# First-pass maxima over two banks and one bank in turn, and the last two value rounds at the change of heads

## The chip, the core and the metric

The kernel runs on one core of a Trainium2 chip. The time is device microseconds of one launch, the median of several runs. The core's engines run side by side and meet only at semaphores: TensorE (PE, with its weight loads shown apart as PEld), VectorE (DVE), ScalarE (ACT), GpSimd (POOL) and SyncE (SP), which here issues all DMAs.

## What is computed

Four graph layers over 2708 nodes with 128 features, each followed by a residual and a layer norm. Nearly all the time is in layer 2, an attention with 128 heads of depth 8:

```python
q = (x @ Wq.T).reshape(d, n, h)          # d = 128 heads, n = 2708 nodes, h = 8
k = (x @ Wk.T).reshape(d, n, h)
v = (x @ Wv.T).reshape(d, n, h)
a = jnp.einsum('dnh,dmh->dnm', q, k) * scale
a = a + spatial_encoding + edge_encoding  # both are the 0/1 matrix adj
a = jax.nn.softmax(a, axis=2)
out = jnp.einsum('dnm,dmh->dnh', a, v)
out = out.reshape(n, h * d)
return out @ Wo.T
```

Each head thus needs a 2708 by 2708 softmax, whose row maximum must be known before the exponentials.

## The kernel before

The queries are cut into four wide blocks of 512 (`MAIN`: 4 tiles of 128 rows) and two narrow blocks of 330 (`REST`: 3 tiles of 110 rows). Within a block all 128 heads follow one another. One head of one block is called a step here: 4 x 128 = 512 wide steps and 2 x 128 = 256 narrow ones. The loop body of every engine (`two_heads`) holds two steps, so every second step ends with a branch.

A step does two things at once.

- **First pass, for the head two steps ahead.** TensorE makes raw scores, queries by keys, in chunks of 452 keys (`score`, L766). A tile of query rows has 6 chunks, so a wide step has 24 and a narrow one 18. Chunk c goes to PSUM bank `c % 3` of `psP`. VectorE adds the matrix and takes the row maximum of each chunk (`largest`, L1244), one instruction per chunk, followed by a short read of its accumulator. When a chunk is consumed the semaphore `taken` goes up, and the score that is to fill the same bank waits for it: chunk c waits for the maximum of chunk c - 3. After the last chunk `whole_max` (L1251) joins the partial maxima, POOL cuts the result in three bf16 parts, and VectorE turns them (`turn_maxima`, L1256).
- **Second pass, for the present head,** in 11 units of 256 keys (`unit`). In an even unit ScalarE first writes the matrix into two banks of `psS` (the seed, L971), and TensorE adds two logit matmuls to it (L771). An odd unit has no seed: TensorE makes one plain logit half, which VectorE adds the matrix to (`add`, L1261), then transposes a piece of the matrix into the other half (L793) and adds a logit matmul to it. ScalarE takes the exponential of the unit (L993). Two pairs of banks alternate, so a unit waits for the exponential two units back. Every four key tiles make a value round (`values`, L803) that sums into the one bank `psO`; there are six rounds (0 to 5), and the last has half-width pieces. After round 5 ScalarE takes the sums out of `psO` (`keep_sums`, L981).

The order on each engine is written out by hand. TensorE's `two_heads` (L822) does for each unit: the unit, one score, the value rounds that stand there, the other scores of the unit. `spread` deals the chunks to the units: in a wide step units 0 to 10 get chunks 0-2, 3-4, 5-6, 7-8, 9-10, 11-13, 14-15, 16-17, 18-19, 20-21, 22-23; in a narrow one 0-1, 2-3, 4, 5-6, 7-8, 9, 10-11, 12-13, 14, 15-16, 17. In a wide step rounds 0 to 3 stand in units 3, 5, 7, 9, and rounds 4 and 5 in units 0 and 1 of the next step (`old_rounds`, L325). In a narrow step rounds 4 and 5 both stand in unit 1 of the next step, rounds 0 and 1 in unit 5, rounds 2 and 3 in unit 9. VectorE's `two_heads` (L1281) puts the add of an odd unit ahead of a chunk whose number it works out from `spread`.

TensorE takes its instructions strictly in order, so a score that waits for its bank holds up the units and value rounds that stand behind it.

Of the kernel before, what the change touches and what calls it, by code (L numbers as in the profile page):

```python
# [60 lines left out]
def chunk(c):  # L61
    return min(CW, N - c * CW)


def program(nc, x, adj, w0, b0, w1, att_src, att_dst, wq, wk, wv, wo, w3, b3, ident_in, out):
    ctx = ExitStack()
    with ctx:
# [54 lines left out]
        part_max = sb("part_max", [P, 2, BT, NC])  # L122
# [194 lines left out]
        def add_at(u):  # L317

            return 3 * (u // 2) + 2

        def chunks_of(s):

            return [(s, c) for c in range(s.kind.chunks)] if s else []

        def old_rounds(s, u):  # L325

            if s.kind is MAIN:
                return range(ROUNDS - 2 + u, ROUNDS - 1 + u) if u < 2 else ()
            return range(ROUNDS - 2, ROUNDS) if u == 1 else ()

        def rounds_at(s, u):

            if s.kind is MAIN:
                return range((u - 3) // 2, (u - 1) // 2) if u >= 3 and u % 2 else ()
            return range((u - 5) // 2, (u - 1) // 2) if u in (5, 9) else ()

        def spread(n, u):
# [276 lines left out]
        def _(pe):  # L614
# [207 lines left out]
            def two_heads(before, now, then, after):  # L822
                freed = [0]
                for turn, (s, n2) in enumerate(zip(now, then)):
                    jobs = chunks_of(n2)
                    pe.wait_ge(kq_exp_in[s.j], 64)
                    pe.sem_inc(kq_exp_in[s.j], -64)
                    pe.wait_ge(max_in[s.j], 16)
                    pe.sem_inc(max_in[s.j], -16)
                    for u in range(UNITS):  # L830
                        unit(s, u, turn)
                        here = jobs[spread(len(jobs), u):spread(len(jobs), u + 1)]
                        for n, c in here[0:1]:
# [8 lines left out]
                        for n, c in here[1:]:  # L842
                            score(n, c, freed)
                    before = s
                if freed[0]:
# [256 lines left out]
        def _(dve):  # L1102
# [133 lines left out]

            def largest(s, c, n, fresh_rows=False):
                t, cc = divmod(c, NC)
                r, w = s.kind.rt, chunk(cc)
# [23 lines left out]

            def first_maxima(s0, s1):
                n = 0
                for c in range(s0.kind.chunks):
                    n += 1
                    largest(s0, c, n, True)
                whole_max(s0)
                for c in range(s1.kind.chunks):  # L1270
                    n += 1
                    largest(s1, c, n)
                    if c == 2:
                        turn_maxima(s0, 1)
# [6 lines left out]
            def two_heads(before, now, then, after):  # L1281
                n = made = 0
                for turn, (s, n1, n2) in enumerate(((now[0], now[1], then[0]), (now[1], *then))):
                    jobs = chunks_of(n2)
                    adds = {u: max(0, spread(len(jobs), u) - 1) for u in range(1, UNITS, 2)}
                    for x in range(len(jobs) + 1):
                        for u in adds:
                            if adds[u] == x:
                                add(s, u, turn)
                        if n1 and x == min(3, len(jobs)):  # L1290
                            made += 1
                            turn_maxima(n1, made)
                        if x < len(jobs):
                            n += 1
                            largest(*jobs[x], n, after and jobs[x][0] is then[0])
                            if x == len(jobs) - 1:
                                whole_max(n2)
                if n:
                    dve.sem_inc(scored, -n)
# [65 lines left out]
```

## Time and profile before

| | |
|---|---|
| Median of 3 runs | 15069.62 us (15068.06 to 15079.09) |
| The profiled execution's own time | 15066.75 us, its span 15065.0 us |
| TensorE matmul busy | 13629.3 us (90%) |
| VectorE busy | 12765.1 us (85%) |
| ScalarE busy | 12307.6 us (82%) |
| GpSimd busy | 941.5 us (6%) |
| Mean granted TensorE clock | 0.973 of full speed |

The span is the stretch from the first to the last instruction; what lies around it is 1.75 us. No engine is busy all the time, and the three large ones are within eight points of one another, so the shares do not say which one sets the time. In the timeline a row gives the start of an instruction, its duration, the engine and source line, what it writes and reads, and in brackets how long the engine had been idle before it and which engine and line released it. Matmuls are pipelined: the start of the next one says more than the modelled end.

### The profile page before, as it was taken

The page shows a single profiled execution, that of the slowest core. Times are in us where ns is not written, and L with a number is a line of the kernel's source. Part 1 is how long each engine was busy: PE and PEld are TensorE (multiplying, and loading weights), DVE is VectorE, ACT ScalarE, POOL GpSimd, SP SyncE. Part 2 cuts the span into 40 slices and gives each one's busy share as a digit, 9 for nine tenths or more (in the row PEclk, how much of TensorE's full clock was granted, in tenths as well). Part 3 has the DMA queues.
Part 4 walks back from the last instruction along what each step waited for, and adds up shares of the span by engine and source line. Part 5 has one row for each costly group of instructions (what it writes and reads, how often), then busy time and mean ns, then how long its engine had stood idle before and what let it go on. Part 6 is the DMA issues. An engine that isn't in the chain of part 4 may idle for free. (4 is left out here: it accounts for less than half of the span.)

```text
span 15065.0 us, 289243 instructions
## 1 busy us (share of the span) xinstructions
PE 13629.3 (90%) x87962; PEld 5845.0 (39%) x87962; DVE 12765.1 (85%) x39829; ACT 12307.6 (82%) x14309; POOL 941.5 (6%) x4629
## 2 busy tenths in 40 slices
PE   5779999998999998999999899999989999899987
PEld 3323333333333333333333333333344444444445
DVE  3778888888888888888888788888878988888875
ACT  1468888888888888888888788888878888888871
POOL 0000000000000000000000000000000000000000
PEclk8989999999999999999999999999999999999997
DMA  6352333332222222222222222222233333333345
GB/s 241 107 141 60 63 61 60 63 61 81 57 56 58 56 56 82 56 58 56 56 58 56 81 57 56 58 56 56 58 80 75 75 74 79 80 75 73 75 99 172
DMA packets 1347747, 1137.92 MB, mean 76 GB/s; under 512 B 875197, under 2 KB 1180245, under 8 KB 1336806
## 3 DMA queue, kind: packets, MB, share of 16 engines
q1 hardware_dynamic: 1347638, 1136.60, 29.7%
q8 instruction: 52, 0.85, 0.0%
q14 instruction: 57, 0.47, 0.0%
HBM read 1011.68 MB, written 135.90 MB: 76 GB/s over the span
## 5 line engine op out<-in xcount | busy, mean ns | idle before, releaser
L1244 DVE CUSTOM_DVE_ANT_0 arena<-psP,arena 128x452 f32<-128x452 f32 (+3 forms) x16896 | 9977.5, 621 | 1455.1 <-PE psP L766 1332.2
L993 ACT ACTIVATE arena<-psS 128x1024 f32<-128x1024 f32 (+1 forms) x8448 | 7538.9, 916 | 878.6 <-PE psS L771 596.7
L771 PE MATMUL psS<-arena 75*128 75x512 bf16 (+1 forms) x16896 | 5291.9, 357 | 893.0 <-ACT psS L971 523.2
L766 PE MATMUL psP<-arena 72*128 72x452 bf16 (+1 forms) x16893 | 5403.5, 362 | 90.2 <-DVE part_max L1244 55.7
L971 ACT ACTIVATE psS<-arena 128x1024 f32<-128x1024 f32 (+1 forms) x4608 | 4271.3, 927 | 295.3 <-DMA arena<-adj_t 149.1
L803 PE MATMUL psO<-arena 128*32 128x512 f32 (+4 forms) x36864 | 4030.6, 525 | 0.8 <-ACT arena L993 0.8
L766 PEld LDWEIGHTS psP<-arena 72*128 72x128 bf16 (+1 forms) x16893 | 1703.0, 106 | 3939.4 <-DVE part_max L1244 2728.3
L1261 DVE TENSOR_TENSOR psS<-psS,arena 128x512 f32<-128x512 f32 (+1 forms) x3840 | 2424.5, 631 | 255.2 <-PE psS L771 254.8
L771 PEld LDWEIGHTS psS<-arena 75*128 75x128 bf16 x16896 | 1556.5, 99 | 2321.1 <-ACT psS L971 976.7
L793 PE MATMUL psS<-ident,arena 128*128 128x128 f32 (+1 forms) x14080 | 2122.6, 269 | 0.0
L793 PEld LDWEIGHTS psS<-ident,arena 128*128 128x128 f32 (+1 forms) x14080 | 1777.4, 141 | 441.5 <-issue 7.7
L803 PEld LDWEIGHTS psO<-arena 128*32 128x32 f32 x36864 | 807.2, 108 | 1703.6 <-issue 1479.9
L1244 DVE DVE_READ_ACCUMULATOR2_ANT part_max<- 128x1 f32 (+1 forms) x16896 | 1392.8, 82 | 0.0
L981 ACT ACTIVATE arena<-psO 128x512 f32<-128x512 f32 (+1 forms) x768 | 415.2, 541 | 654.9 <-ACTq L980 654.9
L1065 POOL COPY arena<-arena 128x168 f32<-128x168 f32 x768 | 248.0, 323 | 9363.9 <-DMA arena<-v_tiles 9363.8
L1071 POOL CAST cut_parts<-neg_max 128x4 bf16<-128x4 f32 x768 | 142.9, 186 | 3256.9 <-DVE neg_max L1251 3256.9
L908 ACT ACTIVATE arena<-psS 128x512 f32<-128x512 f32 (+1 forms) x132 | 73.7, 561 | 283.2 <-PE psS L647 233.7
L1139 DVE COPY arena<-psS 128x512 f32<-128x512 f32 (+1 forms) x132 | 85.4, 647 | 257.0 <-PE psS L647 212.1
L635 PE MATMUL psO<-arena 128*128 128x512 f32 (+2 forms) x528 | 259.8, 579 | 30.3 <-ACT arena L908 29.4
L647 PE MATMUL psS<-ident,arena 128*128 128x128 f32 (+1 forms) x968 | 150.5, 280 | 67.9 <-DMA arena<-in_adj 64.4
L647 PEld LDWEIGHTS psS<-ident,arena 128*128 128x128 f32 (+1 forms) x968 | 124.2, 144 | 178.8 <-issue 166.8
L944 ACT ACTIVATE arena<-arena,as_col 128x1354 f32<-128x1354 f32 x44 | 62.7, 1424 | 131.5 <-PE psP L723 131.5
(113 smaller groups left out, 2786.4 us busy)
## 6 DMA issues: line engine op xcount, KB each, us to landing
arena<-k_parts SPq DMA_DIRECT2D x1536, 380.8 KB
arena<-in_adj SPq DMA_DIRECT2D x30, 2708.0 KB, 12.4
arena<-q_parts SPq DMA_DIRECT2D x3072, 24.0 KB
arena<-v_tiles SPq DMA_DIRECT2D x768, 88.0 KB, 3.0
arena<-in_adj SPq DMA_DIRECT2D x39, 1354.0 KB, 8.8
arena<-att_out SPq DMA_DIRECT2D x84, 576.0 KB, 7.4
att_out<-arena SPq DMA_DIRECT2D x2048, 18.0 KB
arena<-q_parts SPq DMA_DIRECT2D x1536, 15.5 KB
```

What stands on the lines that cost most here:

```text
L635: pe.matmul(psO[:, 0:w], z_or_y(L)[0:r, c, :], aT[0:r, gc % 4, 0:w], start=(c == 0), stop=False, skip_group_check=True).then_inc(g["mm"], 1)
L647: mm = pe.transpose(psS[0:r, gc % 4, t * P:(t + 1) * P], big[:, b % 2, t, c * P:c * P + r], ident[:, :])
L766: pe.matmul(psP[0:r, c % 3, 0:w], q_max[s.j][0:KQ, t * P:t * P + r], k_max[s.j][0:KQ, cc * CW:cc * CW + w], start=True, stop=True).then_in ...
L771: return pe.matmul(psS[:, pair(s.j, u) + x, 0:kind.w].rearrange("p (t n) -> p t n", t=kind.nt), k_exp[s.j][0:KQ + 3, c * P:(c + 1) * P], q ...
L793: pe.matmul(psS[:, pair(s.j, u), t * r:(t + 1) * r], adj_natural[0:r, t, u // 2, :], ident[0:r, 0:r], start=(t == 0), stop=False, is_trans ...
L803: mm = pe.matmul(psO[32 * g:32 * g + 32, n0:n1], vpad[s.j][:, c, :], probs[:, c // 2, c % 2, n0:n1], start=(rnd == 0), stop=last, skip_gro ...
L971: act.activation(psS[:, slot:slot + 2, 0:w], adj_turned[:, seed_at(u):seed_at(u) + 2, 0:w], ACT.Copy)\
L981: act.activation(obuf[s.j][:, 0:s.kind.w], psO[:, 0:s.kind.w], ACT.Copy).then_inc(o_kept, 1)
L993: act.activation(probs[:, u, :, 0:w], psS[:, slot:slot + 2, 0:w], ACT.Exp, scale=2.0)\
L1065: pool.tensor_copy(vpad[s.j][:, 0:T - 1, 0:HD], vraw[s.j][:, 0:T - 1, :])
L1244: dve.tensor_tensor_reduce(junk[0:r, c % 3, 0:w], psP[0:r, c % 3, 0:w], adj_rows[0:r, t, cc * CW:cc * CW + w], 1.0, LOWEST, ALU.add, ALU.m ...
L1261: dve.tensor_tensor(psS[:, bank, 0:w], psS[:, bank, 0:w], adj_turned[:, add_at(u), 0:w], ALU.add)\
```

## The change

Three things change, for all 768 steps or for the wide ones.

- **Pairs and singles.** `largest` takes chunks 0 and 1, 3 and 4, and so on of the three banks in one instruction (two banks, 904 columns), and chunk 2, 5, ... alone (one bank). Each step has a third fewer maxima instructions: 16 in place of 24 in a wide step, 12 in place of 18 in a narrow one. A tile has four partial maxima in place of six. `taken` goes up once per group. On TensorE the first chunk of a pair waits until the whole pair before it is consumed, the second chunk does not wait, and the single waits for the single before it.
- **Adds.** VectorE's adds stand ahead of the first group whose first chunk is not below the number from `spread`. So in wide steps the adds of units 5 and 9 come one chunk later than before, and in narrow steps the adds of units 1 and 3 do.
- **Value rounds of wide steps.** Round 4 moves from unit 0 of the next step to unit 10 of its own, and round 5 from unit 1 to unit 0 of the next step, behind a wait for the head's last exponential. In unit 0 two scores in place of one stand ahead of the round. In narrow steps the rounds stay.

The diff, cut to its core:

```diff
+        def groups_of(s):
+            return [(c, 2 if c % 3 == 0 else 1) for c in range(s.kind.chunks) if c % 3 != 1] if s else []
...
-        def old_rounds(s, u):
+        def old_rounds(before, u):
+            if before.kind is MAIN:
+                return (ROUNDS - 1,) if u == 0 else ()
+            return (ROUNDS - 2, ROUNDS - 1) if u == 1 else ()
...
             if s.kind is MAIN:
-                return range((u - 3) // 2, (u - 1) // 2) if u >= 3 and u % 2 else ()
+                return {3: (0,), 5: (1,), 7: (2,), 9: (3,), 10: (4,)}.get(u, ())
...
                 if c == 2:
                     pe.wait_ge(part_done, s.number)
-                else:
+                elif c % 3 != 1:
                     freed[0] += 1
                     pe.wait_ge(taken, freed[0])
...
+                        early = 2 if u == 0 and s.kind is MAIN else 1
-                        for n, c in here[0:1]:
+                        for n, c in here[0:early]:
                             score(n, c, freed)
                         if before:
-                            for rnd in old_rounds(s, u):
+                            for rnd in old_rounds(before, u):
+                                if u == 0:
+                                    pe.wait_ge(exp_done[before.j], UNITS)
                                 values(before, rnd)
...
                         for rnd in rounds_at(s, u):
+                            if u == UNITS - 1:
+                                pe.wait_ge(exp_done[s.j], UNITS - 1)
                             values(s, rnd)
...
-                dve.tensor_tensor_reduce(junk[0:r, c % 3, 0:w], psP[0:r, c % 3, 0:w], adj_rows[0:r, t, cc * CW:cc * CW + w],
-                                         1.0, LOWEST, ALU.add, ALU.max, part_max[0:r, s.j, t, cc:cc + 1])\
+                if c % 3 == 0:
+                    rows = adj_rows[0:r, t, cc * CW:(cc + 2) * CW].rearrange("p (a n) -> p a n", a=2)
+                    dve.tensor_tensor_reduce(junk[0:r, 0:2, :], psP[0:r, 0:2, 0:CW], rows,
+                                             1.0, LOWEST, ALU.add, ALU.max, best).then_inc(taken, 1)
+                    return
```

On TensorE, from unit 10 of a wide step to unit 1 of the next, this stood in a row before (L771 is a logit, L766 a score, L803 a value round, L793 the transposes of an odd unit):

```order
L771 MATMUL psS<-arena 128x512 x2
L766 MATMUL psP<-arena 128x452
L766 MATMUL psP<-arena 128x448
L771 MATMUL psS<-arena 128x512 x2
L766 MATMUL psP<-arena 128x452
L803 MATMUL psO<-arena 32x512 x4
L766 MATMUL psP<-arena 128x452 x2
L771 MATMUL psS<-arena 128x512
L793 MATMUL psS<-ident,arena 128x128 x4
L771 MATMUL psS<-arena 128x512
L766 MATMUL psP<-arena 128x452
L803 MATMUL psO<-arena 32x256 x4
```

And this stands there now (the lines are four further on):

```order
L775 MATMUL psS<-arena 128x512 x2
L770 MATMUL psP<-arena 128x452
L807 MATMUL psO<-arena 32x512 x4
L770 MATMUL psP<-arena 128x448
L775 MATMUL psS<-arena 128x512 x2
L770 MATMUL psP<-arena 128x452 x2
L807 MATMUL psO<-arena 32x256 x4
L770 MATMUL psP<-arena 128x452
L775 MATMUL psS<-arena 128x512
L797 MATMUL psS<-ident,arena 128x128 x4
L775 MATMUL psS<-arena 128x512
L770 MATMUL psP<-arena 128x452 x2
```

The full round went ahead of the last score of unit 10, the half-width round went from unit 1 into unit 0, and the last score of the step is now behind a value round.

On VectorE, at the change of heads of a wide step, from the joined maximum (L1251) on, this stood before (ISA with psP is the maximum of a chunk, ISA with part_max alone the read of its accumulator):

```order
L1251 TENSOR_REDUCE neg_max<-part_max 128x4
L1244 ISA arena,part_max<-psP,arena 128x452
L1244 ISA part_max 128x1
L1244 ISA arena,part_max<-psP,arena 128x452
L1244 ISA part_max 128x1
L1261 TENSOR_TENSOR psS<-psS,arena 128x512
L1244 ISA arena,part_max<-psP,arena 128x452
L1244 ISA part_max 128x1
L1256 STREAM_TRANSPOSE cut_turned<-cut_parts 128x32
L1244 ISA arena,part_max<-psP,arena 128x452
```

And now:

```order
L1268 TENSOR_REDUCE neg_max<-part_max 128x4
L1257 ISA arena,part_max<-psP,arena 128x904
L1257 ISA part_max 128x1
L1278 TENSOR_TENSOR psS<-psS,arena 128x512
L1261 ISA arena,part_max<-psP,arena 128x452
L1261 ISA part_max 128x1
L1273 STREAM_TRANSPOSE cut_turned<-cut_parts 128x32
L1257 ISA arena,part_max<-psP,arena 128x904
```

Chunks 0 and 1 became one instruction ahead of the add of unit 1, and chunk 3 became the first half of a pair.

On VectorE, at the same place of a narrow step, this stood before:

```order
L1251 TENSOR_REDUCE neg_max<-part_max 110x3
L1244 ISA arena,part_max<-psP,arena 110x452
L1244 ISA part_max 110x1
L1261 TENSOR_TENSOR psS<-psS,arena 128x330
L1244 ISA arena,part_max<-psP,arena 110x452
L1244 ISA part_max 110x1
L1244 ISA arena,part_max<-psP,arena 110x452
L1244 ISA part_max 110x1
L1256 STREAM_TRANSPOSE cut_turned<-cut_parts 128x32
L1244 ISA arena,part_max<-psP,arena 110x452
L1244 ISA part_max 110x1
L1261 TENSOR_TENSOR psS<-psS,arena 128x330
```

And now:

```order
L1268 TENSOR_REDUCE neg_max<-part_max 110x3
L1257 ISA arena,part_max<-psP,arena 110x904
L1257 ISA part_max 110x1
L1278 TENSOR_TENSOR psS<-psS,arena 128x330
L1261 ISA arena,part_max<-psP,arena 110x452
L1261 ISA part_max 110x1
L1273 STREAM_TRANSPOSE cut_turned<-cut_parts 128x32
L1257 ISA arena,part_max<-psP,arena 110x904
L1257 ISA part_max 110x1
L1278 TENSOR_TENSOR psS<-psS,arena 128x330
```

Each add that stood between the two chunks of a pair went behind the pair.

## Rows read from the trace of the kernel before

**Rows 1.** The top of the page.

```profile
span 15065.0 us, 289243 instructions
```

**Rows 2.** The page's costliest group: count, busy us, mean ns, idle before, releaser.

```profile
L1244 DVE CUSTOM_DVE_ANT_0 arena<-psP,arena 128x452 f32<-128x452 f32 (+3 forms) x16896 | 9977.5, 621 | 1455.1 <-PE psP L766 1332.2
```

**Rows 3.** Line 981 alone, 118 wide steps, and its engine's idle time before it.

```profile
L981 ACT ACTIVATE arena<-psO x118: 597/597/597, 6109.9 to 8384.0; 128x512 f32<-128x512 f32 x118
...
  ACTq L980: 145.8, 118
```

**Rows 4.** Line 981 alone, 51 narrow steps: first and last start.

```profile
L981 ACT ACTIVATE arena<-psO x51: 427/428/430, 13700.2 to 14389.2; 128x330 f32<-128x330 f32 x51
```

**Rows 5.** Timeline of TensorE, units 0 to 3 of a wide step.

```profile
6514.03 0.60 PE L771 MATMUL psS<-arena 75*128 75x512 bf16 x2 [0.61 <-ACT psS L971]
...
6515.76 0.56 PE L766 MATMUL psP<-arena 72*128 72x452 bf16 x2
6516.15 0.38 PE L771 MATMUL psS<-arena 75*128 75x512 bf16 x1
...
6517.03 0.35 PE L766 MATMUL psP<-arena 72*128 72x452 bf16 x1
6517.31 0.64 PE L803 MATMUL psO<-arena 128*32 128x256 f32 x8
...
6518.08 0.60 PE L771 MATMUL psS<-arena 75*128 75x512 bf16 x2
6518.52 0.54 PE L766 MATMUL psP<-arena 72*128 72x448 bf16 x2
6519.69 0.39 PE L771 MATMUL psS<-arena 75*128 75x512 bf16 x1 [0.63 <-ACT arena L993]
```

**Rows 6.** Timeline of VectorE, the same step and the change of heads after it.

```profile
6516.16 0.63 DVE L1244 CUSTOM_DVE_ANT_0 arena<-psP,arena 128x452 f32<-128x452 f32 x1 [0.66 <-PE psP L766]
...
6516.71 0.70 DVE L1261 TENSOR_TENSOR psS<-psS,arena 128x512 f32<-128x512 f32 x1
6517.31 0.62 DVE L1244 CUSTOM_DVE_ANT_0 arena<-psP,arena 128x452 f32<-128x452 f32 x1
...
6517.99 0.59 DVE L1244 CUSTOM_DVE_ANT_0 arena<-psP,arena 128x452 f32<-128x452 f32 x1
...
6533.26 0.62 DVE L1244 CUSTOM_DVE_ANT_0 arena<-psP,arena 128x448 f32<-128x448 f32 x1
...
6533.92 0.18 DVE L1251 TENSOR_REDUCE neg_max<-part_max 128x4 f32<-128x24 f32 x1
6534.74 0.63 DVE L1244 CUSTOM_DVE_ANT_0 arena<-psP,arena 128x452 f32<-128x452 f32 x1 [0.64 <-PE psP L766]
```

**Rows 7.** Timeline of the weight loads, the score of chunk 6 in that step.

```profile
6518.64 0.10 PEld L766 LDWEIGHTS psP<-arena 72*128 72x128 bf16 x1 [0.23 <-DVE part_max L1244]
```

**Rows 8.** Timeline of TensorE, units 6, 7 and 9 of a narrow step.

```profile
13222.06 0.45 PE L771 MATMUL psS<-arena 75*128 75x330 bf16 x2
13222.35 0.55 PE L766 MATMUL psP<-arena 72*110 72x452 bf16 x2
13222.73 0.30 PE L771 MATMUL psS<-arena 75*128 75x330 bf16 x1
...
13223.30 0.55 PE L766 MATMUL psP<-arena 72*110 72x452 bf16 x2
...
13225.58 1.32 PE L803 MATMUL psO<-arena 128*32 128x330 f32 x16
13226.83 0.40 PE L766 MATMUL psP<-arena 72*110 72x452 bf16 x1
```

**Rows 9.** Timeline of VectorE beside it: chunk 10, the add of unit 7, chunk 11.

```profile
13222.74 0.63 DVE L1244 CUSTOM_DVE_ANT_0 arena<-psP,arena 110x452 f32<-110x452 f32 x1 [0.48 <-PE psP L766]
...
13223.30 0.50 DVE L1261 TENSOR_TENSOR psS<-psS,arena 128x330 f32<-128x330 f32 x1
13223.71 0.61 DVE L1244 CUSTOM_DVE_ANT_0 arena<-psP,arena 110x448 f32<-110x448 f32 x1
```

More of the change, by code:

```diff
@@ L121, in program @@
         as_col = sb("as_col", [P, 2, T])
-        part_max = sb("part_max", [P, 2, BT, NC])
+        part_max = sb("part_max", [P, 2, BT, 4])
         neg_max = sb("neg_max", [P, BT])
@@ L319, in add_at @@
             return 3 * (u // 2) + 2
+        def groups_of(s):
+            return [(c, 2 if c % 3 == 0 else 1) for c in range(s.kind.chunks) if c % 3 != 1] if s else []
         def chunks_of(s):
             return [(s, c) for c in range(s.kind.chunks)] if s else []
-        def old_rounds(s, u):
-            if s.kind is MAIN:
-                return range(ROUNDS - 2 + u, ROUNDS - 1 + u) if u < 2 else ()
-            return range(ROUNDS - 2, ROUNDS) if u == 1 else ()
+        def old_rounds(before, u):
+            if before.kind is MAIN:
+                return (ROUNDS - 1,) if u == 0 else ()
+            return (ROUNDS - 2, ROUNDS - 1) if u == 1 else ()
         def rounds_at(s, u):
             if s.kind is MAIN:
-                return range((u - 3) // 2, (u - 1) // 2) if u >= 3 and u % 2 else ()
+                return {3: (0,), 5: (1,), 7: (2,), 9: (3,), 10: (4,)}.get(u, ())
             return range((u - 5) // 2, (u - 1) // 2) if u in (5, 9) else ()
@@ L840, in two_heads @@
                         for rnd in rounds_at(s, u):
+                            if u == UNITS - 1:
+                                pe.wait_ge(exp_done[s.j], UNITS - 1)
                             values(s, rnd)
-                        for n, c in here[1:]:
+                        for n, c in here[early:]:
                             score(n, c, freed)
@@ L1238, in largest @@
                 t, cc = divmod(c, NC)
-                r, w = s.kind.rt, chunk(cc)
+                r = s.kind.rt
+                col = 2 * (cc // 3) + cc % 3 // 2
+                best = part_max[0:r, s.j, t, col:col + 1]
                 if fresh_rows and cc == 0:
@@ L1243, in largest @@
                 dve.wait_ge(scored, n)
-                dve.tensor_tensor_reduce(junk[0:r, c % 3, 0:w], psP[0:r, c % 3, 0:w], adj_rows[0:r, t, cc * CW:cc * CW + w],
-                                         1.0, LOWEST, ALU.add, ALU.max, part_max[0:r, s.j, t, cc:cc + 1])\
+                if c % 3 == 0:
[3 more added lines that the diff above has]
+                    return
+                w = chunk(cc)
+                dve.tensor_tensor_reduce(junk[0:r, 2, 0:w], psP[0:r, 2, 0:w], adj_rows[0:r, t, cc * CW:cc * CW + w],
+                                         1.0, LOWEST, ALU.add, ALU.max, best)\
                     .then_inc(part_done if c == s.kind.chunks - 1 else taken, 1)
@@ L1265, in first_maxima @@
                 n = 0
-                for c in range(s0.kind.chunks):
-                    n += 1
+                for c, banks in groups_of(s0):
+                    n += banks
                     largest(s0, c, n, True)
                 whole_max(s0)
-                for c in range(s1.kind.chunks):
-                    n += 1
+                for c, banks in groups_of(s1):
+                    n += banks
                     largest(s1, c, n)
@@ L1283, in two_heads @@
                 for turn, (s, n1, n2) in enumerate(((now[0], now[1], then[0]), (now[1], *then))):
-                    jobs = chunks_of(n2)
-                    adds = {u: max(0, spread(len(jobs), u) - 1) for u in range(1, UNITS, 2)}
-                    for x in range(len(jobs) + 1):
+                    jobs = groups_of(n2)
+                    total = n2.kind.chunks if n2 else 0
+                    adds = {u: max(0, spread(total, u) - 1) for u in range(1, UNITS, 2)}
+                    done = -1
+                    for c, banks in [*jobs, (total, 0)]:
                         for u in adds:
-                            if adds[u] == x:
+                            if done < adds[u] <= c:
                                 add(s, u, turn)
-                        if n1 and x == min(3, len(jobs)):
+                        if n1 and done < min(3, total) <= c:
                             made += 1
                             turn_maxima(n1, made)
[L1293 to L1296, printed above, removed]
+                        done = c
+                        if banks:
+                            n += banks
+                            largest(n2, c, n, after and n2 is then[0])
+                            if c == total - 1:
                                 whole_max(n2)
```

## The prediction, made before the changed kernel was run

> **What bounds the kernel now.** I read the page first, then the two steps in the timeline, engine by engine, and last line 981 alone, which runs once per step and so measures the step. A wide step takes (8384.0 - 6109.9) / 117 = 19.44 us [rows 3], a narrow one (14389.2 - 13700.2) / 50 = 13.78 us [rows 4]. 512 of the one and 256 of the other are 13.5 of the 15.07 ms [rows 1], so a tenth of a microsecond per step is worth 77 us in all.
>
> In a wide step no engine is full; TensorE comes nearest. It stops twice, both times at the change of heads and both times for ScalarE. In unit 3, two scores take 0.39 us (6515.76 to 6516.15), so those begun at 6518.52 are through at 6518.91, but the next logit starts at 6519.69: 0.78 us lost [rows 5]. In unit 0 the printed wait is 0.61 where that one reads 0.63, so some 0.76 us are lost there. Together they are 1.54 us. The stop in unit 3 comes from line 981, before which ScalarE idles 145.8 / 118 = 1.24 us in every wide step [rows 3]: it waits for round 5, which stands in unit 1, and behind it the exponential of unit 1 is late, for which unit 3 waits.
>
> VectorE is not the bound: the reader is to see its waits for scores, 0.66 us at one place [rows 6], 1332 us in all [rows 2]. Nor does it hold TensorE much. A score that waits for its bank starts 0.06 us after the maximum ends (6517.99 + 0.59, then 6518.64 [rows 6, 7]), and with three banks that are freed one by one it seldom waits long.
>
> **The rounds that move.** Nothing is added to TensorE's work. Round 4 takes 1.00 us (6514.03 to 6515.76 less 0.44 for two logits, 6518.08 to 6518.52, and 0.29 for a score ahead of a round, 6517.03 to 6517.31), round 5 takes 0.57 us (6517.31 to 6518.08 less a score of 0.20) [rows 5]. Round 4 now fills unit 10 while ScalarE writes the seed of unit 0, and 1.00 is more than the 0.76 lost there. Round 5 now stands some 0.9 us behind the logits of unit 0, where line 981 came 4.1 us behind them (6109.9 + 21 x 19.437 = 6518.1 [rows 3], against 6514.03 [rows 5]). So line 981 no longer waits, ScalarE gains 1.24 us, and the 0.78 us of unit 3 are covered. I take both old stops as gone: **-1.54 us per wide step**. The new waits, for the last exponentials, I put at nothing: ScalarE has 1.24 us in hand; if that cover were gone they would cost what the stops cost now.
>
> **The price of a pair.** No row shows a maximum over two banks. A column costs 1.04 ns: adds of 512 and 330 columns are 0.60 and 0.41 us from start to next start (6516.71 to 6517.31 [rows 6]; 13223.30 to 13223.71 [rows 9]). A single takes 0.55 us to the next start (6516.16 to 6516.71 [rows 6]), so a pair takes 0.55 + 452 x 1.04 ns = 1.02 us, and releases its banks 0.63 + 0.47 + 0.06 = 1.16 us after its start, where a single does so after 0.68. The ends are 0.94 us (904 columns and no fixed part) and 1.09 us (two singles, nothing saved). I take 1.02, which is the row's slope carried on. The saving on VectorE, 0.08 us per pair, lies on an engine that waits, and I cost it at nothing.
>
> **What the pairs hold up.** TensorE is in order, so a score that waits for two banks holds up all behind it. A maximum starts 0.40 us after its last score (6515.76 + 0.40 = 6516.16 [rows 5, 6]). In a wide step two scores come too soon:
> - Score 15 follows score 13 by one score, two logits and score 14, which is 0.20 + 0.44 + 0.20 = 0.84 us of work. Pair 12-13 starts 0.40 after score 13 and releases 1.16 later. TensorE stops for 1.56 - 0.84 = 0.72 us.
> - Score 6 waits for pair 3-4. From the plain logit of unit 1 VectorE needs 0.40, the add 0.60, single 2 and the turning 0.68 (6517.31 to 6517.99 [rows 6]) and the pair 1.16, or 2.84 us. TensorE needs 0.88 (6516.15 to 6517.03), two scores 0.39, two logits 0.44 and score 5 0.20, or 1.91 us. It stops for 0.93 us.
>
> These 1.65 us take the place of 1.54: +0.11. There is a third thing, in every second step, where the loop ends. VectorE starts its next maximum 1.48 us after the last one of the step (6533.26 to 6534.74 [rows 6]); now that costs nothing, since TensorE waits for ScalarE there. With round 4 ahead of it, the last score stands only 0.20 us ahead of the logits of unit 0. So its maximum starts 0.20 us after these logits, pair 0-1 at 1.68 and ends at 2.70. The add of unit 1 could start at 0.44 + 0.39 + 0.09 + 0.57 + 0.20 + 0.40 = 2.09. It is 0.61 us late, all of which reaches score 6: 0.30 us per step on average. Sum for a wide step: 0.11 + 0.30 = 0.41 us, **x 512 = 210 us**.
>
> A narrow step has nothing to win, as its rounds stay. Its pairs are cut across units. With 0.29 us for two logits, 0.19 per score, 0.57 from the plain logit of an odd unit to its first score [rows 8] and 0.39 from score to maximum (13222.35 to 13222.74 [rows 8, 9]), the stops are:
> - Score 12 behind pair 9-10, and score 6 behind pair 3-4: 0.39 + 1.16 - (0.19 + 0.19 + 0.57) = 0.60 us each.
> - Score 0 behind pair 15-16: 1.55 - (0.19 + 0.29 + 0.19 + 0.29) = 0.59.
> - Scores 14 and 8 behind a single that follows pair and add: the single starts 0.39 + 1.02 + 0.41 = 1.82 after the pair's last score and releases at 2.50; TensorE is there at 1.55 + 0.38 + 0.29 = 2.22. 0.28 each.
> - Score 15 behind pair 12-13: 1.82 + 0.55 + 1.16 = 3.53 less 2.50 + 0.19 + 0.57 = 3.26, or 0.27; score 9 behind pair 6-7, whose second score comes at 2.03: 2.03 + 0.39 + 1.16 - 3.26 = 0.32.
>
> That is 2.94 us. TensorE's work is 6 x 0.29 + 5 x 0.57 + 18 x 0.19 + 2 x 1.25 for two rounds (13225.58 to 13226.83 [rows 8]) + 0.94 for one and a half + 3 x 0.09 ahead of rounds = 11.72 us, so it stops 13.78 - 11.72 = 2.06 us now. The difference is 0.88; the loop's end I put at the same 0.30. 1.18 us **x 256 = 302 us**.
>
> Sum: +512 us on the profiled execution's 15066.75, or 15580 us. The median of the runs shown is 2.9 us above that execution, which is nothing here.
>
> **The rivals.**
> - *VectorE's saving is what counts.* If its queue set the pace, 8 x 512 + 6 x 256 = 5632 pairs would give 5632 x 0.08 = 450 us: 14615 us. For it stands that the maxima are the costliest group [rows 2], against it that VectorE waits in both steps [rows 6, 9]. Chance 0.10. A rule speaks for this one: the Trainium skill, "VectorE: DVE Perf Modes", section "The TRN2 errata", says that each instruction pays a fixed latency (120 cycles at 0.96 GHz from PSUM, 125 ns) and that one large tile pays it once. An estimate by that page is 5632 x 0.125 = 704 us, or 14360 us. The trace shows 0.08 us from start to start [rows 6].
> - *A pair costs hardly more than a single.* Each 0.01 us on the pair moves two stops of a wide step and about five of a narrow one, 2 x 512 + 5 x 256 = 23 us. The change is level at 1.02 - 512 / 2300 = 0.80 us for a pair, and faster below. With 0.55 it would be 512 - 47 x 23 = 570 us faster, 14500 us. Against it stands the slope of 1.04 ns in rows 6 and 9; nothing speaks for it. Chance 0.05.
> - *The stops are shorter than their sum.* If weight loads that run ahead hide 0.18 us of each, two stops of a wide step and seven of a narrow one lose 2 x 0.18 x 512 + 7 x 0.18 x 256 = 507 us: 15072 us. Chance 0.07 within 0.2% of now, 0.02 below it. Against it: in rows 7 the wait, 0.06 us behind a maximum's end, is the weight load's own, so the load doesn't run ahead of its bank.
> - *The second bank costs a fixed part again.* A pair at 1.17 us adds 15 x 23 = 345 us: 15925 us. Chance 0.08.
> - That the change does not do what it says is ruled out by the order: one instruction of 904 columns, and the rounds moved.
>
> **How the numbers follow.** The forecast, 0.68, has its own range. Below: a pair at 0.94 (-184) and no loss at the loop's end (-154 - 77), 15165. Above: a pair at 1.09 (+161) and 0.1 us per step of reading error (+77), 15820. The range given reaches from the level case to the dear pair, 15060 to 15930, and leaves out 0.17. A run of this kernel can tell a difference of about 0.2%. Slower: 0.68 + 0.08 = 0.76; the same 0.07; faster 0.10 + 0.05 + 0.02 = 0.17.
>
> **What would show it.** In the trace of the changed kernel line 981 of a wide step has no wait before it. The maxima of 904 columns last about 1.09 us. TensorE waits for VectorE's maxima at scores 15 and 6 of a wide step and at seven scores of a narrow one, and no longer for ScalarE at the change of heads. A wide step takes 19.85 us, alternately 19.55 and 20.15, a narrow one 14.96. A wide step near 18 us would mean that the handover of two banks is cheap and the sum wrong; a narrow step that stays at 13.8 would mean that its stops were already there.

## The result, and the profile after

| | before | after |
|---|---|---|
| Median of the runs on one chip | 15073.5 us (4 runs) | 15684.56 us (15674.66 to 15691.46, 4 runs) |
| The profiled execution's own time | 15066.75 us | 15688.15 us, its span 15686.3 us |
| TensorE, VectorE, ScalarE busy | 90, 85, 82% | 89, 80, 80% |
| Mean granted TensorE clock | 0.973 | 0.967 |

The changed kernel is slower: ratio 1.0405, 95% interval [1.0387, 1.0423]. The profiled executions differ by 621 us, of which the prediction had 512.

The page of the changed kernel: its span, busy time by engine, and the groups of the maxima (L1257 pairs, L1261 singles), the scores (L770), the logits (L775) and the step's line (L990, which was L981).

```profile
span 15686.3 us, 277979 instructions
...
PE 13927.5 (89%) x87962; PEld 5922.1 (38%) x87962; DVE 12493.4 (80%) x28565; ACT 12496.0 (80%) x14309; POOL 941.8 (6%) x4629
...
L1257 DVE CUSTOM_DVE_ANT_0 arena<-psP,arena 128x904 f32<-128x904 f32 (+1 forms) x5632 | 6164.3, 1095 | 2110.6 <-PE psP L770 1894.1
L770 PE MATMUL psP<-arena 72*128 72x452 bf16 (+1 forms) x16893 | 5605.6, 366 | 1099.4 <-DVE part_max L1257 1017.0
L775 PE MATMUL psS<-arena 75*128 75x512 bf16 (+1 forms) x16896 | 5303.7, 358 | 201.7 <-ACT psS L980 96.0
...
L1261 DVE CUSTOM_DVE_ANT_0 arena<-psP,arena 128x452 f32<-128x452 f32 (+3 forms) x5632 | 3493.0, 620 | 321.1 <-PE psP L770 320.6
...
L990 ACT ACTIVATE arena<-psO 128x512 f32<-128x512 f32 (+1 forms) x768 | 406.0, 529 | 1.3 <-ACTq L989 1.3
```

VectorE was busy 12765.1 us and is now busy 12493.4: the merged maxima do save work there. But TensorE now idles 1099.4 us ahead of scores, 1017.0 of them for pairs, and VectorE in turn idles 2110.6 us ahead of pairs, where the one group of before had 1455.1 [rows 2]. Pairs last 1095 ns (1.09 us was forecast) and singles 620. Ahead of line 990 ScalarE idles 1.3 us over all 768 steps, where it idled 1.24 us in each wide step [rows 3]. Ahead of logits TensorE idles 201.7 us, 96.0 of them for ScalarE's seeds; in the page of the kernel before it was 893.0:

```profile
L771 PE MATMUL psS<-arena 75*128 75x512 bf16 (+1 forms) x16896 | 5291.9, 357 | 893.0 <-ACT psS L971 523.2
```

Line 990 of the changed kernel, alone, in the two stretches of [rows 3] and [rows 4] (the second reaches further):

```profile
L990 ACT ACTIVATE arena<-psO x116: 577/579/581, 6110.7 to 8391.4; 128x512 f32<-128x512 f32 x116
...
L990 ACT ACTIVATE arena<-psO x78: 427/428/430, 13706.8 to 14889.5; 128x330 f32<-128x330 f32 x78
```

That is 19.83 us per wide step and 15.36 per narrow one; 19.85 and 14.96 were forecast. The means hide a pattern. Single steps, from start to start of line 990 in the timeline of ScalarE:

```profile
6508.08 0.58 ACT L990 ACTIVATE arena<-psO 128x512 f32<-128x512 f32 x1
6527.59 0.58 ACT L990 ACTIVATE arena<-psO 128x512 f32<-128x512 f32 x1
6547.51 0.58 ACT L990 ACTIVATE arena<-psO 128x512 f32<-128x512 f32 x1
6566.99 0.58 ACT L990 ACTIVATE arena<-psO 128x512 f32<-128x512 f32 x1
```

Wide steps alternate: over all of them the two medians are 19.49 and 19.93, where before both were 19.44. Narrow steps alternate at 14.92 and 15.5, where before both were 13.7. On top of that, 27 wide steps take 21.5 us each. In these TensorE runs a stretch at the lower level of its clock, as shown further down.

### The profile page after: what moved, and what is told of

It reads as the page before. It is cut to its first block and busy times, and to the rows that moved or that the text cites. A ratio compares the mean times of both kernels' runs of the same rounds, so it can differ in the third digit from the quotient of the medians.

```text
span 15686.3 us, 277979 instructions
## 1 busy us (share of the span) xinstructions
PE 13927.5 (89%) x87962; PEld 5922.1 (38%) x87962; DVE 12493.4 (80%) x28565; ACT 12496.0 (80%) x14309; POOL 941.8 (6%) x4629
## 5 line engine op out<-in xcount | busy, mean ns | idle before, releaser
L1257 DVE CUSTOM_DVE_ANT_0 arena<-psP,arena 128x904 f32<-128x904 f32 (+1 forms) x5632 | 6164.3, 1095 | 2110.6 <-PE psP L770 1894.1
L770 PE MATMUL psP<-arena 72*128 72x452 bf16 (+1 forms) x16893 | 5605.6, 366 | 1099.4 <-DVE part_max L1257 1017.0
L775 PE MATMUL psS<-arena 75*128 75x512 bf16 (+1 forms) x16896 | 5303.7, 358 | 201.7 <-ACT psS L980 96.0
L807 PE MATMUL psO<-arena 128*32 128x512 f32 (+4 forms) x36864 | 4078.5, 530 | 0.8 <-ACT arena L1002 0.8
L770 PEld LDWEIGHTS psP<-arena 72*128 72x128 bf16 (+1 forms) x16893 | 1685.3, 106 | 5549.7 <-DVE part_max L1257 2848.8
L1261 DVE CUSTOM_DVE_ANT_0 arena<-psP,arena 128x452 f32<-128x452 f32 (+3 forms) x5632 | 3493.0, 620 | 321.1 <-PE psP L770 320.6
L775 PEld LDWEIGHTS psS<-arena 75*128 75x128 bf16 x16896 | 1632.4, 100 | 1221.3 <-issue 277.1
L797 PEld LDWEIGHTS psS<-ident,arena 128*128 128x128 f32 (+1 forms) x14080 | 1790.0, 142 | 497.8 <-issue 14.0
L1261 DVE DVE_READ_ACCUMULATOR2_ANT part_max<- 128x1 f32 (+1 forms) x5632 | 465.4, 83 | 0.0
L1257 DVE DVE_READ_ACCUMULATOR2_ANT part_max<- 128x1 f32 (+1 forms) x5632 | 465.4, 83 | 0.0
L990 ACT ACTIVATE arena<-psO 128x512 f32<-128x512 f32 (+1 forms) x768 | 406.0, 529 | 1.3 <-ACTq L989 1.3
## 6 DMA issues: line engine op xcount, KB each, us to landing
arena<-q_parts SPq DMA_DIRECT2D x1536, 15.5 KB
```

The lines of the kernel that those rows point to most:

```text
L775: return pe.matmul(psS[:, pair(s.j, u) + x, 0:kind.w].rearrange("p (t n) -> p t n", t=kind.nt), k_exp[s.j][0:KQ + 3, c * P:(c + 1) * P], q ...
L797: pe.matmul(psS[:, pair(s.j, u), t * r:(t + 1) * r], adj_natural[0:r, t, u // 2, :], ident[0:r, 0:r], start=(t == 0), stop=False, is_trans ...
L807: mm = pe.matmul(psO[32 * g:32 * g + 32, n0:n1], vpad[s.j][:, c, :], probs[:, c // 2, c % 2, n0:n1], start=(rnd == 0), stop=last, skip_gro ...
L990: act.activation(obuf[s.j][:, 0:s.kind.w], psO[:, 0:s.kind.w], ACT.Copy).then_inc(o_kept, 1)
L1257: dve.tensor_tensor_reduce(junk[0:r, 0:2, :], psP[0:r, 0:2, 0:CW], rows, 1.0, LOWEST, ALU.add, ALU.max, best).then_inc(taken, 1)
L1261: dve.tensor_tensor_reduce(junk[0:r, 2, 0:w], psP[0:r, 2, 0:w], adj_rows[0:r, t, cc * CW:cc * CW + w], 1.0, LOWEST, ALU.add, ALU.max, best)\
```

## The experiments

All were run in rounds beside the kernel before (15073 to 15075 us). "Step" is the median distance of the line that empties `psO`, for both heads of the loop body.

**The rounds alone.** The kernel before with the new places of rounds 4 and 5, and single maxima.

```diff
-                return range((u - 3) // 2, (u - 1) // 2) if u >= 3 and u % 2 else ()
+                return {3: (0,), 5: (1,), 7: (2,), 9: (3,), 10: (4,)}.get(u, ())
...
+            if before.kind is MAIN:
+                return (ROUNDS - 1,) if u == 0 else ()
```

> The kernel before with the value rounds moved as in the change, and every maximum still over one bank. Theory (the two-bank handover costs, the moved rounds gain): ScalarE's pause before line 981 is gone, the two stops of TensorE at the change of heads (1.54 us of a wide step) too. What is left of VectorE's stops with single banks, by the prediction's own working: score 15 0.04 us, score 6 0.45 us, and at the loop's end 0.35 us on average. A wide step takes 17.81 + 0.84 = 18.65 us, a narrow one stays at 13.78, the kernel at about 14660 us. Rival (the moved rounds are at fault, by holding up the last score and the exponentials): slower than before, 15300 us or more.

14678.95 us, ratio 0.9742 [0.9726, 0.9758]. Wide steps 18.37 and 19.0, mean 18.69; narrow ones stay at 13.7. This half of the change wins 394 us, as expected. The timeline of TensorE, units 2 and 3 of a shorter step, shows what is left:

```profile
6530.23 0.36 PE L766 MATMUL psP<-arena 72*128 72x448 bf16 x1
6530.87 0.36 PE L766 MATMUL psP<-arena 72*128 72x452 bf16 x1 [0.28 <-DVE part_max L1249]
6531.10 0.39 PE L771 MATMUL psS<-arena 75*128 75x512 bf16 x1
```

Score 6 starts 0.64 us after score 5, where 0.20 is work, so 0.44 are lost for VectorE; 18.37 - 0.44 = 17.93 us of work. The prediction had 19.44 - 1.54 = 17.90.

**The pairs alone.** The changed kernel with the rounds of wide steps back at their old places.

```diff
-                return {3: (0,), 5: (1,), 7: (2,), 9: (3,), 10: (4,)}.get(u, ())
+                return range((u - 3) // 2, (u - 1) // 2) if u >= 3 and u % 2 else ()
...
-            if before.kind is MAIN:
-                return (ROUNDS - 1,) if u == 0 else ()
+            if s.kind is MAIN:
+                return range(ROUNDS - 2 + u, ROUNDS - 1 + u) if u < 2 else ()
```

> The changed kernel with its value rounds back where they stood before: pairs and singles alone. Theory: a wide step keeps the stop of 0.76 us in unit 0, gets 0.72 us at score 15, and at score 6 a stop of about 0.9 us that lies over the 0.78 us of unit 3: about 20.2 us. A narrow step is that of the changed kernel, 15.2 us. Together about 15870 us, slower than the changed kernel. Rival (the moved rounds are at fault): a wide step at or below 19.4 us, and the kernel at 15450 us or less.

16081.01 us, ratio 1.0668 [1.065, 1.0686]; wide steps 20.60, narrow ones as in the changed kernel. Right in sign, 0.4 us per wide step too low. TensorE in units 0 to 2:

```profile
6512.99 0.55 PE L770 MATMUL psP<-arena 72*128 72x452 bf16 x2
6514.35 0.60 PE L775 MATMUL psS<-arena 75*128 75x512 bf16 x2 [0.81 <-ACT psS L975]
...
6517.13 0.38 PE L775 MATMUL psS<-arena 75*128 75x512 bf16 x1
6517.64 0.36 PE L770 MATMUL psP<-arena 72*128 72x452 bf16 x1
...
6519.15 0.35 PE L770 MATMUL psP<-arena 72*128 72x448 bf16 x1
6520.08 0.36 PE L770 MATMUL psP<-arena 72*128 72x452 bf16 x1 [0.58 <-DVE part_max L1252]
```

Unit 0 still loses 0.97 us for ScalarE (14.35 - 12.99 less 0.39 for two scores), score 3 0.29 (17.64 - 17.13 less 0.22), score 6 0.73, and score 15 another 0.73: 2.72 on top of 17.9 is 20.62. My expectation had left out score 3, which waits for pair 0-1 because round 5 no longer stands between them, and had the stop of unit 0 too short. The two halves of the change give -394 and +1008 us, together +614; the whole gives +611.

**Narrow blocks with singles, first form.** The changed kernel with single maxima in narrow blocks.

```diff
+            if s and s.kind is REST:
+                return [(c, 1) for c in range(s.kind.chunks)]
...
-                elif c % 3 != 1:
+                elif c % 3 != 1 or s.kind is REST:
```

> The changed kernel with single banks in the narrow blocks alone (their maxima, waits and adds as before); the wide blocks are as in the change. Theory: narrow steps go back to 13.7 us and the loss there, 384 us in steady steps and some 40 us in steps at half clock, goes: about 15260 us. A wide step stays at 19.49 and 19.93 us in turn. Rival (the narrow steps are slow for something else of the change, such as four partial maxima or the length of the loop): they stay near 15.2 us and the kernel near 15680 us.

16154.2 us, ratio 1.0717 [1.0699, 1.0735]; narrow steps 17.55 and 17.63. That is neither theory, and the cause lay in the edit: where wide blocks end, one handover is outstanding (the pair 21-22), and singles need two. From there on each narrow score waits for the maximum two chunks back, in place of three. TensorE in a narrow step:

```profile
12405.53 0.40 PE L772 MATMUL psP<-arena 72*110 72x452 bf16 x1 [0.56 <-DVE part_max L1263]
...
12411.45 0.40 PE L772 MATMUL psP<-arena 72*110 72x452 bf16 x1 [1.35 <-DVE part_max L1263]
...
12415.67 0.40 PE L772 MATMUL psP<-arena 72*110 72x452 bf16 x1 [0.52 <-DVE part_max L1263]
```

It measures by accident what one bank of lookahead is worth here. The 36 narrow steps that ran wholly at full clock take 15.3 to 15.9 us but for one, some 2 us more than 13.7. The other 216 hold a stretch at the lower level (the mean granted clock from 11500 to 12500 us is 0.85), and their median is 17.63: the rest of the 4 us came with the clock.

**The same, mended.** The first narrow head's chunk 1 neither waits nor counts.

```diff
-                elif c % 3 != 1 or s.kind is REST:
+                elif c % 3 != 1 or (s.kind is REST and not (c == 1 and s is fresh[0])):
```

> The changed kernel, but narrow blocks take single-bank maxima again, with three banks freed one by one also behind the change from wide to narrow blocks (the first head's chunk 1 neither waits nor counts). Theory (the handover of two banks makes the narrow steps longer): narrow steps fall from 14.92 / 15.5 us to 13.7 as before the change, wide steps stay at 19.49 / 19.93, and the half-clock stretches of narrow steps go; 256 x 1.5 = 384 us and some 43 us less, about 15260 us. Rival (something else in the changed program makes narrow steps longer, such as the place of the adds): narrow steps stay near 15 us and the time near 15680.

15249.97 us, ratio 1.0118 [1.0101, 1.0135]; narrow steps 13.6 to 13.7, wide ones 19.49 and 19.93. As the first theory had it: pairs in narrow blocks cost 435 us, steps at the lower clock included. The adds of units 1 and 3 go back to their old places with the singles, so this run does not tell the pairs from the later adds.

**The handover without the instruction.** Moved rounds and single maxima, but `taken` goes up once for banks 0 and 1, as with a pair.

```diff
-                else:
+                elif c % 3 != 1:
                     freed[0] += 1
                     pe.wait_ge(taken, freed[0])
...
+                if c % 3 != 0:
+                    ins.then_inc(part_done if c == s.kind.chunks - 1 else taken, 1)
```

> Rounds moved as in the change, every maximum over one bank in an instruction of its own, but TensorE gets banks 0 and 1 back together, after the second of them is consumed, as in the change. This has the coarse handover without the long instruction: VectorE may begin with the first bank of a pair at once. Theory (both ends of the handover count: TensorE waits for two banks, and VectorE for two scores): a wide step about 19.75 us (score 15 0.59, score 6 1.00, loop's end 0.35), since there both scores of a pair come in a row; a narrow step, whose pairs are cut across units, about 13.9 us: some 15270 us. Rival 1 (the late release alone counts): as the changed kernel, 15680 us. Rival 2 (the long instruction alone counts): as with the rounds moved alone, 14660 us.

16358.57 us, ratio 1.0855 [1.0837, 1.0873], far above the 15270 expected. The shorter wide step takes 19.43, as expected without the loop's end (the changed kernel: 19.49). TensorE loses 0.99 us at score 6 and 0.62 at score 15 there, 1.61 for the 1.64 of the changed kernel, so in wide steps two banks handed back together cost the same without any wide instruction. The longer one takes 24.94 (21.6 in the last wide block), which no theory had. Stretches of TensorE in and after a longer step (us, busy, granted clock as a share of full speed, DMA share, GB/s):

```profile
6502.00:6518.00 16.00, 15.54 (x102) 1.00 0.27 68
6518.30:6522.00 3.70, 2.53 (x13) 0.99 0.03 2
6522.00:6526.00 4.00, 4.00 (x16) 0.50 0.41 108
6526.00:6530.00 4.00, 4.00 (x15) 0.50 0.67 165
```

Three stops for VectorE leave TensorE busy 2.53 of 3.70 us at the loop's end; right behind them it runs eight microseconds at 1.2 GHz. The stop is paid a second time in clock. Narrow steps take 13.80 and 14.52, 0.26 above the 13.9 expected on average. That is 0.45 us above the 13.7 of before, where the changed kernel is 1.5 above it. So in narrow steps the late release alone makes less than a third of the loss; the rest must come with what this kernel leaves out, above all the wide instruction that waits for both scores and the later adds; the two were not run apart.

**The two scores moved.** The changed kernel with score 6 in unit 3 and score 15 in unit 7, each with the next score ahead of the unit's round. VectorE's order stays.

```diff
+                        at = [0, 3, 5, 6, 9, 11, 14, 15, 18, 20, 22, 24]
+                        wide = s.kind is MAIN and len(jobs) == 24
+                        here = jobs[at[u]:at[u + 1]] if wide else jobs[spread(len(jobs), u):spread(len(jobs), u + 1)]
+                        early = 2 if u == 0 and s.kind is MAIN or wide and u in (3, 7) else 1
```

> The changed kernel, but in wide steps score 6 stands in unit 3 in place of unit 2, score 15 in unit 7 in place of unit 6, and two scores in place of one stand ahead of the value rounds of units 3 and 7. Pairs, maxima and VectorE's order stay. Theory (the two stops are the handover meeting a score that comes too soon): both stops go, wide steps fall from 19.49 / 19.93 by 0.73 + 0.75 us to 18.0 / 18.45, narrow ones stay; 512 x 1.48 = 758 us less and some 40 us for half-clock steps that no longer come, about 14890 us. Rival (a pair costs time wherever its scores stand, because VectorE or the banks are what is short): the stops turn up at other scores, wide steps stay within 0.2 us and the time near 15680.

15056.34 us, ratio 0.9988 [0.9979, 0.9998]. Wide steps fall to 18.49 and 18.66. Both stops are gone, and with them the 21.5 us steps: 628 us from the place of two scores among TensorE's instructions, so a pair is not dear in itself. But 1.64 us of stops gave 1.0 in the shorter step and 1.27 in the longer. TensorE in units 2 and 3 shows why:

```profile
6540.43 0.36 PE L770 MATMUL psP<-arena 72*128 72x448 bf16 x1
6541.30 0.39 PE L775 MATMUL psS<-arena 75*128 75x512 bf16 x1 [0.50 <-ACT arena L1004]
```

Unit 3 waits 0.67 us (0.87 less a score of 0.20) for the exponential of unit 1. This is the old stop of [rows 5], which had stood hidden behind score 6.

**Score 23 first.** The changed kernel with the last score ahead of round 4.

```diff
-                        early = 2 if u == 0 and s.kind is MAIN else 1
+                        early = 2 if u in (0, UNITS - 1) and s.kind is MAIN else 1
```

> The changed kernel, but score 23, the last of a wide step, stands ahead of value round 4 in unit 10 in place of behind it. Theory (in every second wide step the loop's end holds VectorE up behind the late last score): the longer wide step falls from 19.93 to 19.49, its half-clock cases (27 steps of 21.5 us) go too; 256 x 0.44 = 113 and some 40 us less, about 15530 us. Rival (the alternate 19.93 comes from the loop's end alone, whatever the last score does): steps and time stay, 15680.

15560.76 us, ratio 1.0329 [1.0312, 1.0346]. Wide steps 19.46 and 19.67: the longer one falls by 0.26 us, and no wide step within a block takes 21.5 us any more. The two still differ by 0.21 us, where it was 0.44, so the late last score causes about half of the alternation.

**Singles, put in order.** First the moved rounds with singles, score 6 in unit 3 and score 23 first; then with score 23 first alone.

```diff
+                        at = [0, 3, 5, 6, 9, 11, 14, 16, 18, 20, 22, 24]
+                        early = 2 if u in (0, UNITS - 1) and s.kind is MAIN or wide and u == 3 else 1
```

> Singles with the moved rounds (the kernel of 14679 us), and in wide steps score 6 in unit 3 with scores 6 and 7 ahead of its round, and score 23 ahead of round 4. Theory (what is left of stops there is score 6 waiting behind the add of unit 1, 0.44 us in every step, and 0.5 us more at score 5 where the loop ends): wide steps fall from 18.37 / 19.0 to 17.95 each, 512 x 0.74 = 379 us less, about 14300 us. Rival (ScalarE, busy 17.4 us of such a step, or VectorE, 17.2 us, is the next bound): steps of 18.3 and more, 14500 or above.

14630.75 us, ratio 0.9707 [0.9691, 0.9723], 330 us above the theory. Wide steps are 18.55 both. As with pairs, the stop of score 6 gave way to one of 0.66 us in unit 3. In TensorE's timeline:

```profile
6519.62 0.36 PE L766 MATMUL psP<-arena 72*128 72x448 bf16 x1
6520.48 0.39 PE L771 MATMUL psS<-arena 75*128 75x512 bf16 x1 [0.51 <-ACT arena L1000]
```

This kernel and the one with pairs and the two scores moved have nearly the same wide step, 18.55 and 18.58 on average, which bears on the saving on VectorE, though they differ in the places of scores 15 and 23 as well. Engine by engine over 6500 to 8000 us (the columns are PE, PEld, DVE, ACT, POOL), singles, then pairs:

```profile
6500.00:8000.00 1500.00, 1459.14 (x9218) 576.77 (x9215) 1387.87 (x4449) 1399.89 (x1456) 97.58 (x482) 1.00 0.24 60
```

```profile
6500.00:8000.00 1500.00, 1464.31 (x9207) 580.38 (x9205) 1330.66 (x3151) 1411.90 (x1455) 98.42 (x486) 1.00 0.24 60
```

VectorE is busy 17.16 us of a step with singles and 16.48 with pairs: 0.68 us, or 0.085 for each of eight pairs. No time comes of it here; in both kernels TensorE stops for ScalarE in unit 3.

> Singles with the moved rounds (the kernel of 14679 us), and only score 23 ahead of value round 4. Theory (in the longer of its two wide steps the loop's end delays VectorE; score 6 stays where it was, and its stop of 0.44 us only covers the wait for ScalarE's exponential of unit 1 that came out when score 6 was moved): wide steps go from 18.37 / 19.0 to 18.37 each, 256 x 0.63 = 161 us less, about 14520 us. Rival (the stop of score 6 adds to the wait for ScalarE): 18.55 or more, 14630 as with score 6 moved.

14527.44 us, ratio 0.9638 [0.9625, 0.9652]: wide steps 18.36 each, the first theory. Score 6 may stay: its stop and that of unit 3 overlap. This is the best of all the kernels, 3.6% faster than before.

**The rounds of narrow steps, too.** The same with all blocks on the rounds of the wide ones.

```diff
-            if before.kind is MAIN:
-                return (ROUNDS - 1,) if u == 0 else ()
-            return (ROUNDS - 2, ROUNDS - 1) if u == 1 else ()
+            return (ROUNDS - 1,) if u == 0 else ()
```

> The same with score 23 first, and the narrow blocks get the value rounds of the wide ones: one round each in units 3, 5, 7, 9 and 10 and the last in unit 0 of the next step, two scores ahead of the round in unit 0, line 981's step behind the exponential of unit 0. Theory (narrow steps of 13.70 us hold 12.1 us of TensorE work; their stops for ScalarE come from two rounds that stand in one unit and from round 5 in unit 1): narrow steps fall to about 12.9 us, 256 x 0.8 = 205 us less than with score 23 alone, about 14320 us. Rival (narrow steps are held by ScalarE's and VectorE's own work, 12.0 and 12.4 us of 13.7): above 13.4 us, 14430 or more.

Undecided: four runs gave 14554.78, 14999.0, 15909.94 and 15992.3 us, a spread that the other kernels don't have. The profiled one, 15909.94, says where it comes from. Stretches of TensorE in narrow blocks:

```profile
10600.00:12600.00 2000.00, 2000.00 (x8789) 0.50 0.17 44
13000.00:13200.00 200.00, 197.03 (x1565) 1.00 0.30 77
```

At full clock its narrow steps take 13.1 to 13.4 us, a little better than 13.7 and between the two theories; at the lower level 23.4. The engine stays there for 2000 us on end, with a recorded busy share of 100%. Even the best of the four runs is no faster than the kernel without the edit.

## Why the prediction was right or wrong

Slower was forecast with a chance of 0.76 and came, by 4%; the time is 105 us above the forecast of 15580 and inside the range. By its steps:

- **The price of a pair** held. VectorE's rows of a pair and the add behind it, in a wide step:

```profile
6513.46 1.10 DVE L1257 CUSTOM_DVE_ANT_0 arena<-psP,arena 128x904 f32<-128x904 f32 x1 [0.18 <-PE psP L770]
...
6514.48 0.69 DVE L1278 TENSOR_TENSOR psS<-psS,arena 128x512 f32<-128x512 f32 x1
```

  1.10 us, and 1.02 to the next start, as worked out from the slope of a single and two adds. The rivals of a cheap pair and of a fixed part for the second bank fall.
- **Scores 15 and 6** held, as TensorE's rows of the changed kernel show:

```profile
6508.77 0.36 PE L770 MATMUL psP<-arena 72*128 72x448 bf16 x1
6509.88 0.36 PE L770 MATMUL psP<-arena 72*128 72x452 bf16 x1 [0.75 <-DVE part_max L1257]
...
6516.25 0.35 PE L770 MATMUL psP<-arena 72*128 72x452 bf16 x1
6517.18 0.36 PE L770 MATMUL psP<-arena 72*128 72x452 bf16 x1 [0.58 <-DVE part_max L1257]
```

  Score 6 comes 1.11 us after score 5 and score 15 0.93 after score 14. Less 0.20 of work that is 0.91 and 0.73 us lost, forecast at 0.93 and 0.72. The printed waits are 0.15 us shorter than what is lost. The rival by which stops are shorter than their sum falls with these sizes, and moving the two scores took the stops away.
- **"I take both old stops as gone"** was wrong for one of them. The stop of unit 0 is gone; that of unit 3 was 0.78 and comes out again, 0.67 long, where score 6 is moved. The line that empties `psO` no longer waits, but it and the seed still stand ahead of the exponential of unit 1: in that kernel ScalarE starts the seed at 6538.79, this line at 6539.75 and the exponential at 6540.23, and TensorE's logit starts at 6541.30. The sum didn't notice, since score 6 stops for longer at the same place and the two overlap. Singles with moved rounds show the same: score 6 could be freed without gain.
- **The loop's end** was put too high in wide steps: 0.61 us every second step was forecast, 0.44 came (19.93 - 19.49). Nor does it all reach score 6. TensorE at the start of a longer step:

```profile
6527.22 0.38 PE L775 MATMUL psS<-arena 75*128 75x512 bf16 x1
6527.57 0.55 PE L770 MATMUL psP<-arena 72*128 72x452 bf16 x2
6527.96 0.60 PE L775 MATMUL psS<-arena 75*128 75x512 bf16 x2
6528.72 0.36 PE L770 MATMUL psP<-arena 72*128 72x448 bf16 x1 [0.16 <-DVE part_max L1261]
6529.83 0.36 PE L770 MATMUL psP<-arena 72*128 72x452 bf16 x1 [0.75 <-DVE part_max L1257]
```

  Score 3 loses 0.13 us (0.35 less 0.22 for a logit) and score 5 0.32 (0.76 less 0.44), while score 6 stops as in the shorter step. In narrow steps it was right, 0.6 against 0.60. Wide steps in all: +0.27 us on average for +0.41, or 140 us for 210.
- **The narrow step** was the term mis-sized downward: +0.88 without the loop's end was forecast, 14.92 - 13.7 = 1.2 us came. TensorE, one shorter step:

```profile
13803.95 0.30 PE L775 MATMUL psS<-arena 75*128 75x330 bf16 x1
13804.69 0.59 PE L770 MATMUL psP<-arena 72*110 72x452 bf16 x2 [0.44 <-DVE part_max L1257]
...
13808.95 0.44 PE L775 MATMUL psS<-arena 75*128 75x330 bf16 x2
13809.84 0.59 PE L770 MATMUL psP<-arena 72*110 72x452 bf16 x2 [0.45 <-DVE part_max L1257]
...
13813.53 0.35 PE L770 MATMUL psP<-arena 72*110 72x448 bf16 x1
13814.16 0.40 PE L770 MATMUL psP<-arena 72*110 72x452 bf16 x1 [0.28 <-DVE part_max L1257]
```

  Score 12 loses 0.60 us (0.74 less 0.14 of work) and score 0 0.60 (0.89 less 0.29), as forecast; score 6 0.43 where 0.60 was forecast. The seven listed stops sum to 2.6 us for 2.94. What was not listed adds 0.55: 0.16 ahead of unit 3's logit, and 0.04 to 0.09 us at nearly every start behind a wait. And the old stops were less than 2.06, because 13.78 us [rows 4] is a mean over steps of 13.7 and a few of 15.3. Narrow steps in all: +1.5 us for +1.18, or 384 us for 302.
- **TensorE's clock** was in no step of the prediction. Stretches of the changed kernel, a longer wide step (first two) and a narrow one:

```profile
7553.00:7556.40 3.40, 2.49 (x13) 1.00 0.03 2
7556.40:7560.00 3.60, 3.60 (x16) 0.58 0.29 63
13488.00:13491.60 3.60, 3.06 (x27) 1.00 0.03 2
13491.60:13496.40 4.80, 4.55 (x26) 0.64 0.41 98
```

  Where the stops of a longer step have left TensorE busy 2.49 of 3.40 us, it sometimes comes out of them at half its clock. 27 wide steps lose 1.6 us so, 43 us in all; 27 narrow ones lose 56, against 13 before: some 86 us together.
- 140 + 384 + 86 = 610 of the 621 us. The medians stand here for every step, those at the changes of blocks too, so the 11 us left are assigned to nothing. That the sum came so near is in part luck: wide steps were put 70 us too high and narrow ones 82 too low, and the stop of unit 3 cost nothing only because score 6 stops for longer at the same place.
- **VectorE's saving** was put at nothing, and no run speaks against that: 0.68 us less work per wide step left the step where it was, in two kernels that differ in the places of two scores as well. The Trainium skill, "VectorE: DVE Perf Modes", section "The TRN2 errata", has it that a large tile pays the fixed latency once where several pay it each; by its 120 cycles at 0.96 GHz from PSUM a merge would save an estimated 125 ns. The trace agrees that a merged instruction is cheaper, but by 0.085 us, which is what counts here. The time went the other way: VectorE waits 2110.6 us ahead of pairs, and TensorE 1017.0 for their release.

What stays open is the rest of the alternation of wide steps with score 23 first (0.2 us), how the loss of narrow steps divides between the wide instruction and the later adds, whether moving scores would help there as in wide steps, and what brings the kernel with spread narrow rounds to the lower clock in one run and not in another.

## What to carry to other kernels

When one instruction frees two of three buffers, the producer has less lookahead: count for each producer instruction how much of its own in-order work lies between filling the pair and needing it back, and move those with too little behind a long piece of work, which here took the wide step with pairs from 19.71 to 18.58 us on average. Judge a merge of instructions by the engine that waits for the release, not by the one that saves work. And before a stop is written off as gone, ask which other wait ends at the same place: of two that overlap, only the longer shows.

## What was not expected of the hardware

TensorE's granted clock fell to 0.50 right behind short stops: busy 2.49 of 3.40 us ahead of one fall, 2.53 of 3.70 ahead of another. With 0.26 us less in the longer wide step (score 23 first) no wide step inside a block showed it any more. And the lower level can last: 2000 us on end at 0.50 with a busy share of 100%, in a kernel of which another run took 1355 us less.
